# The first batch of a key phase: modulation columns ahead, the second batch's norm two units earlier, and two weights' lower parts on VectorE

## The chip, the cores and the metric

One core of a Trainium2 chip runs the whole program. The metric is the device time of one execution in microseconds (us); lower is better. The five engines that appear are TensorE (PE in the profile; its weight loads are PEld), VectorE (DVE), ScalarE (ACT), GpSimd (POOL) and SyncE (SP), which here only issues DMAs.

## The reference, cut to what matters

A transformer block with adaptive layer norm: an attention with random softmax features (Performer), then a feed-forward net with two LoRA experts. Only the parts that the change touches are spelled out.

```python
mod = (silu(c) @ wmod).reshape(8, 6, 1, 256)        # sa, ca, ga, sb, cb, gb
h = layernorm(x) * (1 + ca) + sa                     # x: 8 batches x 512 tokens x 256
q, k, v = h @ Wq, h @ Wk, h @ Wv                     # 16 heads of 64
# keys: features of one global maximum
dd   = einsum('bhnd,md->bhnm', dn * k, P)            # dn = 64 ** -0.25, P: 64 x 64
diag = 0.5 * dn * dn * sum(k * k, -1)
kp   = ratio * (exp(dd - diag - max(dd)) + EPS)
# queries the same with a maximum per row; out = qp (kp^T v) / (qp . sum kp)
x = x + ga * (out @ Wo + bo)
# second half: h = layernorm(x) * (1 + cb) + sb; x = x + gb * two experts of relu(h wi + lora) wo
```

## The kernel before, in words

Large matrices are held as two float16 parts: the upper part (HI) is the value rounded, the lower part (LO) what is left of it after HI is subtracted. A product is the sum of three of the part products (`PARTS`). Usually ScalarE writes HI and GpSimd writes LO with a subtraction (`lower`, L473, one line for all of them, so rows are told apart by the tile's name); in the first batch VectorE writes the LO of the key weights (`key_weight_lo`, L1372) and of the folded weights (`fold_lo`, L1379).

The program has two phases. The **key phase** goes over eight batches: `keys(b, par, has_u, has_next)` exists once on each engine. Batch 0 is written out with `has_u` false, batches 1 to 6 run in a loop, and batch 7 is written out. A batch has eight units s = 0 to 7. In one unit TensorE multiplies h by the key weights (6 matmuls of 512 columns), then by the folded weights `wkp_s` = Wk P (6 more), both L638. ScalarE squares the first product (L1078). VectorE sums the squares (L1386), takes the maximum (L1390), and writes the shifted scores (L1394). Batch 0 has beside this the one-time work: the fold of Wk with P (TensorE, L696), the modulation columns (L689), the second modulation columns and gate rows behind the last unit (L689, L715), and the upper and lower parts of the late weights, six pieces k = 0 to 5 of 128x1024: two of the query weights wq, two of the first feed-forward weights wi, two of the second, wo2 (`late_weight(k)`). ScalarE's unit s makes piece s - 1 in two passes (L1113 scales in place, L1115 writes HI), GpSimd writes LO. The pieces of wq and wi lie in the buffer `kexp`, so the first key exponential waits until four of them are lowered (w_lo at 6 with the two key weights).

The norm of batch b + 1 is made during batch b: statistics on VectorE (`ln_stats`, L1344 to L1355), the power on GpSimd (`ln_power`, L477), `ln_apply` on VectorE (four TENSOR_SCALARs, L1362), then two groups of transposes on TensorE behind units 4 and 5 (`transpose_x`, L630), a HI and a float copy of h for each on ScalarE (`h_copy`, L1068, L1069), and LO on GpSimd (`h_lower`). For batch 0 the same steps stand at the start of the program. In batch 0, `ln_stats` of batch 1 stands behind VectorE's unit 2 and `ln_apply` behind unit 3.

Nothing is scheduled by a planner: each engine runs its own list in the order in which the code writes it, and semaphores (`wait_ge`, `then_inc`) tie the lists. SyncE issues every DMA in one list too. Rings that matter: TensorE's key product of unit n needs the square of n - 2, its score product needs the scores of unit n - 4 written, ScalarE's square of n needs the sum of squares of n - 2.

## Time and profile before

| | |
|---|---|
| Median of 3 runs | 908.73 us (907.48 to 909.66) |
| The profiled execution | 907.77 us |
| Its span, first to last instruction | 906.0 us |
| TensorE busy | 825.4 us (91%) |
| VectorE busy | 640.7 us (71%) |
| ScalarE busy | 481.0 us (53%) |
| GpSimd busy | 484.3 us (53%) |
| Granted TensorE clock, mean | 0.957 |

How to read it: the busy times are of one profiled execution, and each is a union over the instructions of one engine. The granted clock is a share of full speed: 1.00 is 2.4 GHz and 0.50 is 1.2 GHz. The page cuts the span into 40 slices of 22.65 us; the first digits of its line for TensorE are 4, 6, 9, 9. A row of the timeline gives start, length, engine, line, operation and tile; behind it in brackets stands the idle time in front and what ended it. "x4" is four instructions run together. A stretch's row in the table of stretches gives busy times of PE, PEld, DVE, ACT and POOL, each with its count.

### The profile page before, as it was taken

The numbers are of one execution on the slowest core, as the hardware profiler recorded it, in microseconds if no ns is written. First come the engines' busy times: TensorE is split into PE (matmuls) and PEld (weight loads), VectorE is DVE, ScalarE is ACT, GpSimd is POOL, SyncE is SP. The second block draws the span as 40 slices with busy tenths as digits, with TensorE's granted clock in tenths as the row PEclk, the third lists the DMA queues.
The fourth block names the chain that finished last, engine by engine and source line by source line (L and its number), as shares of the span: only waits on it lengthen the run. The fifth ranks groups of instructions, "written<-read, shape, count | busy, mean of one in ns | idle before, by whom it ended". The sixth has DMA issues, their size and how long they took to land.

```text
span 906.0 us, 17600 instructions
## 1 busy us (share of the span) xinstructions
PE 825.4 (91%) x6217; PEld 523.3 (58%) x6217; DVE 640.7 (71%) x1345; ACT 481.0 (53%) x803; POOL 484.3 (53%) x393
## 2 busy tenths in 40 slices
PE   4699999999999979958599999999999999997876
PEld 3244555645456446735458658577586685773734
DVE  4856556374563964585798998998989989897412
ACT  3464636456364544342484683865837838557152
POOL 3553425243252323254587585886866868867222
PEclk9889999999999999868799999999999999999979
DMA  8500000000000000122141340432502404224000
GB/s 303 170 23 24 1 24 24 0 23 0 23 0 23 1 1 1 25 39 76 23 98 33 76 107 13 88 81 50 118 19 68 104 12 108 60 59 98 1 30 24
DMA packets 82717, 46.41 MB, mean 51 GB/s; under 512 B 71826, under 2 KB 75994, under 8 KB 82674
## 3 DMA queue, kind: packets, MB, share of 16 engines
q1 hardware_dynamic: 82674, 45.84, 20.1%
q8 instruction: 26, 0.43, 0.2%
q14 instruction: 17, 0.14, 0.1%
HBM read 24.79 MB, written 4.25 MB: 32 GB/s over the span
## 4 chain that ended last, share of the span: by engine, by line
PE 34%; issue 23%; POOL 21%; DVE 15%; ACT 5%; DMA 1%; POOLq 0%; DVEq 0%; SPq 0%; ACTq 0%
PE bank L638 8%; PE bank L654 6%; POOL kexp L473 6%; POOL w L473 4%; POOL work L535 3%; PE bank L904 3%; DVE xhat L1362 3%; POOL xhat L473 3%; PE bank L806 2%; PE bank L856 2%; PE bank L886 2%; POOL rstd L477 2%; PE bank L871 1%; POOL wkp_s L473 1%; PE bank L630 1%
## 5 line engine op out<-in xcount | busy, mean ns | idle before, releaser
L473 POOL TENSOR_TENSOR kexp<-scores,kexp 128x1024 f16<-128x1024 f32 x32 | 69.9, 2185 | 116.7 <-ACT kexp L1088 116.7
L473 POOL TENSOR_TENSOR wkp_s<-sq_f,wkp_s 128x512 f16<-128x512 f32 x64 | 82.5, 1290 | 82.4 <-DVE wkp_s L1544 82.4
L1386 DVE TENSOR_REDUCE kdg<-sq_f 128x8 f32<-128x512 f32 x64 | 43.8, 684 | 90.8 <-ACT sq_f L1078 90.8
L806 PE MATMUL bank<-hT,wq_s 128*128 (+1 forms) x384 | 100.8, 403 | 0.0
L638 PE MATMUL bank<-wk_s,hT 128*128 128x512 f16 x384 | 96.3, 388 | 3.8 <-issue 3.8
L886 PE MATMUL bank<-xhat,wi_s 128*128 128x512 f16 x384 | 95.3, 385 | 4.0 <-DVE wk_s L1644 2.6
L473 POOL TENSOR_TENSOR kexp<-wk_s,kexp 128x512 f16<-128x512 f32 x64 | 76.4, 1203 | 36.3 <-ACT kexp L1192 36.3
L638 PE MATMUL bank<-wkp_s,hT 128*128 128x512 f16 x384 | 95.5, 386 | 0.0
L904 PE MATMUL bank<-wo_s,kexp 128*128 128x256 f16 x768 | 89.8, 275 | 1.5 <-DVE wk_s L1644 1.5
L654 PE MATMUL bank<-kexp,xhat 128*128 128x512 f16 x384 | 89.0, 379 | 1.6 <-POOL kexp L473 0.9
L856 PE MATMUL bank<-featT,scores 128*128 128x256 f16 x768 | 87.7, 272 | 2.3 <-DVE wk_s L1644 2.2
L904 PEld LDWEIGHTS bank<-wo_s,kexp 128*128 128x128 f16 x768 | 75.1, 99 | 11.7 <-DVE wk_s L1644 1.8
L856 PEld LDWEIGHTS bank<-featT,scores 128*128 128x128 f16 x768 | 74.3, 98 | 12.8 <-DVE wk_s L1644 2.7
L535 POOL TENSOR_TENSOR work<-work,qrec 128x512 f32<-128x512 f32 x64 | 69.8, 1091 | 20.0 <-DVE qrec L1583 20.0
L473 POOL TENSOR_TENSOR w<-work,w 128x512 f16<-128x512 f32 x64 | 73.5, 1154 | 4.8 <-ACT w L1158 4.8
L1142 ACT ACTIVATE wkp_s<-bank 128x512 f16<-128x512 f32 x64 | 37.9, 592 | 68.6 <-PE bank L806 62.4
L1158 ACT ACTIVATE w<-work 128x512 f16<-128x512 f32 x64 | 40.1, 626 | 62.8 <-POOL work L535 62.1
L1095 ACT ACTIVATE featT<-bank,ca_cur 128x512 f32<-128x512 f32 x32 | 22.0, 687 | 94.1 <-PE bank L654 94.1
L1644 DVE SCALAR_TENSOR_TENSOR wk_s<-bank,val_pair,wk_s 128x512 f32<-128x512 f32 x64 | 47.5, 742 | 25.8 <-ACT bank L1186 21.7
L638 PEld LDWEIGHTS bank<-wkp_s,hT 128*128 (+1 forms) x384 | 38.3, 100 | 47.1 <-issue 3.3
L638 PEld LDWEIGHTS bank<-wk_s,hT 128*128 (+1 forms) x384 | 38.1, 100 | 47.1 <-issue 8.1
L654 PEld LDWEIGHTS bank<-kexp,xhat 128*128 128x128 f16 x384 | 36.9, 98 | 47.7 <-POOL kexp L473 3.8
(171 smaller groups left out, 1694.4 us busy)
## 6 DMA issues: line engine op xcount, KB each, us to landing
x_in<-in_L_attn_x SPq DMA_DIRECT2D x16, 512.0 KB, 3.4
out_x<-xhat SPq DMA_DIRECT2D x8, 512.0 KB
work<-k_scratch SPq DMA_DIRECT2D x7, 512.0 KB, 3.9
scores<-w SPq DMA_TRANSPOSE x128, 2.5
row_a<-rows_scratch SPq DMA_DIRECT2D x8, 256.0 KB, 3.4
hT<-in_wk_t SPq DMA_DIRECT2D x1, 1024.0 KB, 6.2
featT<-in_L_attn_Wk SPq DMA_DIRECT2D x1, 1024.0 KB, 8.7
kexp<-in_L_attn_Wq SPq DMA_DIRECT2D x1, 1024.0 KB, 7.9
```

The lines of the kernel that those rows point to most:

```text
L473: return pool.tensor_tensor(out, value, hi, ALU.subtract)
L535: pool.tensor_tensor(heads(qk[p % 2]), heads(qk[p % 2]), qrec[p % 2][:, :].unsqueeze(2).to_broadcast([P, 2 * TC, M]), ALU.mult).then_inc(s ...
L638: op = pe.matmul(dst[:, :], hT[:, b, st, c, j * P:(j + 1) * P], w[:, mv, c, half * T:(half + 1) * T], start=(a == 0 and c == 0), stop=(a = ...
L654: op = pe.matmul(bank[KF_BANK][:, :], xhat2[par][:, st, j, c * P:(c + 1) * P], kx[:, mv, j, T * half:T * (half + 1)], start=(a == 0 and j ...
L806: op = pe.matmul(bank[PROJ_BANKS[p % 2]][:, :], wq_s[:, st, c, p * P:(p + 1) * P], hT[:, b, mv, c, :], start=(a == 0 and c == 0), stop=(a ...
L856: op = pe.matmul(bank[Y_BANKS[k]][:, (j % 2) * D:(j % 2 + 1) * D], attw[:, st, p, j * P:(j + 1) * P], g_s[:, mv, p, :], start=(p == 0 and ...
L886: pe.matmul(dst[:, :], wi_s[:, st, c, u * P:(u + 1) * P], h2T[:, mv, c, :], start=(a == 0 and c == 0), stop=False)
L904: op = pe.matmul(bank[OUT_BANKS[j // 2]][:, (j % 2) * D:(j % 2 + 1) * D], relu_sum[:, st, f, j * P:(j + 1) * P], wo2_s[:, mv, f, :], start ...
L1142: act.activation(proj[p % 2][:, HI, :], bank[PROJ_BANKS[p % 2]][:, :], ACT.Copy, scale=1.0 / W_UP).then_inc(s_hi, 1)
L1158: act.activation(w2[p % 2][:, HI, :], qk[p % 2], ACT.Copy).then_inc(s_wh, 1)
L1386: dve.tensor_reduce(kdg[s % 2][:, :], heads(sq_f[s % 2][:, :]), AX.X, ALU.add).then_inc(s_kdg, 1)
L1644: dve.scalar_tensor_tensor(out=sum_f[f % 2], in0=bank[FFN_BANKS[f % 3]][:, :], scalar=val_pair[:, 0:1], in1=relu0[f % 2], op0=ALU.mult, op ...
```

## The change: what it does

Four edits, all in and ahead of batch 0 of the key phase; the later batches and the query phase have the same instructions in the same order.

1. The first 512 columns of wmod are loaded ahead of wkT. TensorE does the modulation columns first, then both groups of transposes, then both halves of the fold. ScalarE makes the h copies, key weight 0, fold 0, key weight 1, fold 1; VectorE the same order, with h's two lower parts (`first_h_lo`) in front, which GpSimd had before.
2. `ln_stats` and `ln_apply` of batch 1 stand behind units 0 and 1 (in batches with `has_u` they stay behind 2 and 3).
3. The lower parts of the two query pieces (k = 0, 1) are VectorE's, behind units 2 and 3; ScalarE writes their HI in one pass from the unscaled source.
4. GpSimd waits for batch 1's xhat and for both query pieces, then lowers wi, wi, h 0, h 1, wo2, wo2 (before: wq, wq, wi, wi, wo2, h 0, wo2, h 1).

```diff
             sp.dma_start(pfeat_f[DH:P, M:P], pT).then_inc(s_pre, 16)
+            sp.dma_start(wmod_s[:, :, 0:2 * D], ...).then_inc(s_wmod[0], 16)
             sp.dma_start(wkT_f, wkT.rearrange("(a p) d -> p a d", p=P)).then_inc(s_wkT, 16)
-            sp.dma_start(wmod_s[:, :, 0:2 * D], ...).then_inc(s_wmod[0], 16)
...
                 else:
                     ln_power(b + 1)
-                    for k in range(6):
+                    pool.wait_ge(s_xhat, b + 2)
+                    pool.wait_ge(w_lo, 4)
+                    for k in range(2, 6):
                         src, hi, lo, _ = late_weight(k)
                         pool.wait_ge(w_hi, k + 3)
                         lower(lo, src, hi).then_inc(w_lo, 1)
-                        if k >= 4:
-                            h_lower(b + 1, k - 4, hT_of(b + 1))
+                        if k == 3:
+                            h_lower(b + 1, 0, hT_of(b + 1))
+                            h_lower(b + 1, 1, hT_of(b + 1))
 
             ln_power(0)
-            h_lower(0, 0, hT_of(0))
-            h_lower(0, 1, hT_of(0))
...
+            pe.wait_ge(p_dve, 3)
+            pe.wait_ge(s_wmod[0], 16)
+            mod_columns((0, 1, 2, 3), 5)
+            pe.wait_ge(c_pool, 2)
+            pe.wait_ge(s_xhat, 1)
+            transpose_x(0, bank[6])
+            transpose_x(1, bank[7])
             pe.wait_ge(p_pf, 1)
             pe.wait_ge(s_wkT, 16)
             fold(0)
-            pe.wait_ge(p_dve, 3)
-            pe.wait_ge(s_wmod[0], 16)
-            mod_columns((0, 1, 2, 3), 5)
             fold(1)
...
-                        act.activation(src, src, ACT.Copy, scale=W_UP).then_inc(w_up, 1)
-                        act.wait_ge(w_up, s)
-                        act.activation(hi, src, ACT.Copy).then_inc(w_hi, 1)
+                        if s < 3:
+                            act.activation(hi, src, ACT.Copy, scale=W_UP).then_inc(w_hi, 1)
+                        else:
+                            act.activation(src, src, ACT.Copy, scale=W_UP).then_inc(w_up, 1)
+                            act.wait_ge(w_up, s - 2)
+                            act.activation(hi, src, ACT.Copy).then_inc(w_hi, 1)
...
-            fold_hi(0)
             h_copy(0, 0, hT_of(0), bank[6], first=True)
             h_copy(0, 1, hT_of(0), bank[7], first=True)
             key_weight_hi(0)
+            fold_hi(0)
+            key_weight_hi(1)
             fold_hi(1)
-            key_weight_hi(1)
...
+            def first_h_lo(c):
+                dve.wait_ge(s_hh, 2 * c + 2)
+                dve.tensor_tensor(hT[:, 0, LO, c, :], h_f[:, c, :], hT[:, 0, HI, c, :], ALU.subtract).then_inc(s_hT, 1)
+
+            def query_weight_lo(k):
+                src, hi, lo, _ = late_weight(k)
+                dve.wait_ge(w_hi, k + 3)
+                dve.scalar_tensor_tensor(out=lo, in0=src, scalar=W_UP, in1=hi, op0=ALU.mult, op1=ALU.subtract).then_inc(w_lo, 1)
+
-            fold_lo(0)
             mod_columns(0, 5)
             dve.tensor_copy(mod_cur[:, :], modT[:, 0, 0:4]).then_inc(s_modc, 1)
+            first_h_lo(0)
+            first_h_lo(1)
             key_weight_lo(0)
+            fold_lo(0)
+            key_weight_lo(1)
             fold_lo(1)
-            key_weight_lo(1)
...
-                    if has_next and s == 2:
+                    if has_next and s == (2 if has_u else 0):
                         dve.wait_ge(s_x, 16 * (b + 2))
                         ln_stats(b + 1, x_in, modT[:, b + 1, 0:4])
-                    if has_next and s == 3:
+                    if has_next and s == (3 if has_u else 1):
                         dve.wait_ge(s_xl, b + 1)
                         ln_apply(b + 1, x_in)
+                    if not has_u and s in (2, 3):
+                        query_weight_lo(s - 2)
```

What stands in a row now, at three places. TensorE from the start of the program to the first unit, before (xhat is the normed x, silu_c with hT are the modulation columns, pfeat_f with hT the fold, since wmod and wkT lie in hT's later batches):

```order
L630 MATMUL bank<-ident,xhat 128x128 [waits xhat_ready,pool_constants_ready]
L630 MATMUL bank<-ident,xhat 128x128 x7
L696 MATMUL bank<-pfeat_f,hT 128x128 [waits wkT_loaded,pfeat_steps]
L696 MATMUL bank<-pfeat_f,hT 128x128 x7
L689 MATMUL bank<-silu_c,hT 128x8 [waits wmod_part0_loaded,silu_steps]
L689 MATMUL bank<-silu_c,hT 128x8 x7
L696 MATMUL bank<-pfeat_f,hT 128x128 x8
L638 MATMUL bank<-wk_s,hT 128x512 [waits fold_lo,weight_lo,hT_ready]
```

and after:

```order
L685 MATMUL bank<-silu_c,hT 128x8 [waits wmod_part0_loaded,silu_steps]
L685 MATMUL bank<-silu_c,hT 128x8 x7
L631 MATMUL bank<-ident,xhat 128x128 [waits xhat_ready,pool_constants_ready]
L631 MATMUL bank<-ident,xhat 128x128 x7
L692 MATMUL bank<-pfeat_f,hT 128x128 [waits wkT_loaded,pfeat_steps]
L692 MATMUL bank<-pfeat_f,hT 128x128 x15
```

The modulation columns moved from between the two halves of the fold to the front.

VectorE in batch 0 from the last instruction of unit 2, before (each unit is kdg, mx, scores; stats to var_eps is `ln_stats`, xhat `ln_apply`):

```order
L1394 SCALAR_TENSOR_TENSOR scores<-bank,kdg 128x512 [waits key_diag]
L1344 BN_STATS stats<-x_in 128x6 [waits x_loaded]
L1344 BN_STATS stats<-x_in 128x6 x3
L1350 COPY mod_cur<-modT 128x4 [waits stats_done,hT_hi]
L1352 BN_AGGR meanvar<-stats 128x2 x4
L1355 TENSOR_SCALAR var_eps<-meanvar 128x4 [waits aggregated]
L1386 TENSOR_REDUCE kdg<-sq_f 128x8 [waits key_square]
L1390 TENSOR_REDUCE mx<-bank 128x8 [waits key_scores_mm]
L1394 SCALAR_TENSOR_TENSOR scores<-bank,kdg 128x512 [waits key_diag]
L1362 TENSOR_SCALAR xhat<-x_in,meanvar,rstd 128x256 [waits rstd_ready,hT_mm,xhat_lo]
L1362 TENSOR_SCALAR xhat<-x_in,meanvar,rstd 128x256 x3
```

and after, from the last instruction of unit 0:

```order
L1397 SCALAR_TENSOR_TENSOR scores<-bank,kdg 128x512 [waits key_diag]
L1347 BN_STATS stats<-x_in 128x6 [waits x_loaded]
L1347 BN_STATS stats<-x_in 128x6 x3
L1353 COPY mod_cur<-modT 128x4 [waits stats_done,hT_hi]
L1355 BN_AGGR meanvar<-stats 128x2 x4
L1358 TENSOR_SCALAR var_eps<-meanvar 128x4 [waits aggregated]
L1389 TENSOR_REDUCE kdg<-sq_f 128x8 [waits key_square]
L1393 TENSOR_REDUCE mx<-bank 128x8 [waits key_scores_mm]
L1397 SCALAR_TENSOR_TENSOR scores<-bank,kdg 128x512 [waits key_diag]
L1365 TENSOR_SCALAR xhat<-x_in,meanvar,rstd 128x256 [waits rstd_ready,hT_mm,xhat_lo]
L1365 TENSOR_SCALAR xhat<-x_in,meanvar,rstd 128x256 x3
```

The statistics moved from behind unit 2 to behind unit 0, the apply from behind unit 3 to behind unit 1. Behind unit 2 now stands a query piece, and another behind unit 3.

GpSimd from the first norm's power (rstd) to the end of its batch 0, before (wq_s, wi_s, wo_s are the late pieces, wo_s being wo2; the first hT pair is batch 0, the later ones batch 1):

```order
L477 TENSOR_TENSOR rstd<-var_eps,neg_half 128x4 [waits variance_ready]
L473 TENSOR_TENSOR hT<-h_f,hT 128x512 [waits hT_hi] x2
L473 TENSOR_TENSOR xhat<-xhat 128x1024 [waits xhat_hi]
L477 TENSOR_TENSOR rstd<-var_eps,neg_half 128x4 [waits variance_ready]
L473 TENSOR_TENSOR wq_s<-kexp,wq_s 128x1024 [waits weight_hi] x2
L473 TENSOR_TENSOR wi_s<-kexp,wi_s 128x1024 [waits weight_hi] x2
L473 TENSOR_TENSOR wo_s<-featT,wo_s 128x1024 [waits weight_hi]
L473 TENSOR_TENSOR hT<-h_f,hT 128x512 [waits hT_hi]
L473 TENSOR_TENSOR wo_s<-featT,wo_s 128x1024 [waits weight_hi]
L473 TENSOR_TENSOR hT<-h_f,hT 128x512 [waits hT_hi]
```

and after:

```order
L477 TENSOR_TENSOR rstd<-var_eps,neg_half 128x4 [waits variance_ready]
L473 TENSOR_TENSOR xhat<-xhat 128x1024 [waits xhat_hi]
L477 TENSOR_TENSOR rstd<-var_eps,neg_half 128x4 [waits variance_ready]
L473 TENSOR_TENSOR wi_s<-kexp,wi_s 128x1024 [waits weight_hi,weight_lo,xhat_ready]
L473 TENSOR_TENSOR wi_s<-kexp,wi_s 128x1024 [waits weight_hi]
L473 TENSOR_TENSOR hT<-h_f,hT 128x512 [waits hT_hi] x2
L473 TENSOR_TENSOR wo_s<-featT,wo_s 128x1024 [waits weight_hi] x2
```

Its first two h parts and the query pieces are gone, the first wi piece has three waits, and batch 1's h parts stand between wi and wo2.

## Rows read from the trace of the kernel before

**Rows 1.** Table of stretches: start:end, length, busy time per engine, clock, DMA share, GB/s.

```profile
8.76:11.60 2.84, 2.84 (x14) 2.84 (x15) 0.00 (x0) 0.00 (x0) 0.00 (x0) 1.00 1.04 410
36.00:44.00 8.00, 0.04 (x1) 0.00 (x0) 8.00 (x6) 1.38 (x2) 7.83 (x4) 0.69 0.45 158
18.70:25.40 6.70, 4.91 (x12) 1.81 (x13) 5.12 (x8) 2.84 (x5) 2.60 (x2) 0.50 0.53 189
39.20:49.30 10.10, 5.27 (x15) 2.45 (x16) 7.25 (x7) 2.99 (x4) 4.63 (x3) 0.50 0.17 60
59.60:62.90 3.30, 3.30 (x9) 0.86 (x8) 0.54 (x1) 0.79 (x1) 2.12 (x1) 0.50 0.00 0
```

**Rows 2.** Timeline about the hold (start, length, engine, line), last L1362's min/median/max ns.

```profile
35.96 8.02 DVE L1362 TENSOR_SCALAR xhat<-x_in,meanvar,rstd 128x256 f32<-128x256 f32 x4
...
39.54 4.29 POOL L473 TENSOR_TENSOR wi_s<-kexp,wi_s 128x1024 f16<-128x1024 f32 x2
...
44.03 1.12 PE L630 MATMUL bank<-ident,xhat 128*128 128x128 f32 x4 [8.00 <-DVE xhat L1362]
...
L1362 DVE TENSOR_SCALAR xhat<-x_in,meanvar,rstd x32: 399/403/2205, 7.2 to 270.4; 128x256 f32<-128x256 f32 x32
```

**Rows 3.** Chain of waits behind the first batch: start, length, what.

```profile
79.08 2.59 PE bank L638 x12
```

**Rows 4.** Timeline of the start: TensorE, then ScalarE, then VectorE.

```profile
8.76 1.94 PE L630 MATMUL bank<-ident,xhat 128*128 128x128 f32 x8 [8.76 <-DVE xhat L1362]
10.49 2.58 PE L696 MATMUL bank<-pfeat_f,hT 128*128 128x128 f32 x16
12.90 1.85 PE L689 MATMUL bank<-silu_c,hT 128*128 128x8 f32 x16
14.61 2.03 PE L696 MATMUL bank<-pfeat_f,hT 128*128 128x128 f32 x16
...
20.49 2.72 PE L638 MATMUL bank<-wk_s,hT 128*128 128x512 f16 x6 [3.85 <-issue]
...
15.29 0.78 ACT L1068 ACTIVATE hT<-bank,mod_cur 128x512 f16<-128x512 f32 x1 [1.59 <-DVE mod_cur L1448]
...
17.96 1.06 ACT L1055 ACTIVATE wk_s<-featT 128x1024 f16<-128x1024 f32 x1
...
19.05 1.33 DVE L1372 SCALAR_TENSOR_TENSOR wk_s<-featT,wk_s 128x1024 f16<-128x1024 f32 x1 [3.80 <-ACT wk_s L1055]
...
21.51 1.21 DVE L1372 SCALAR_TENSOR_TENSOR wk_s<-featT,wk_s 128x1024 f16<-128x1024 f32 x1
```

**Rows 5.** SyncE's issues, then the DMA view: KB each, us from issue to landing.

```profile
3.25 0.59 SPq L349 DMA_DIRECT2D hT<-in_wk_t  x1
...
4.50 0.47 SPq L351 DMA_DIRECT2D featT<-in_L_attn_Wk  x1
...
hT<-in_wk_t SPq DMA_DIRECT2D x1, 1024.0 KB, 6.2
featT<-in_L_attn_Wk SPq DMA_DIRECT2D x1, 1024.0 KB, 8.7
```

**Rows 6.** Timeline of units 3 to 7: ScalarE's squares, then VectorE.

```profile
32.19 0.60 ACT L1078 ACTIVATE sq_f<-bank 128x512 f32<-128x512 f32 x1
...
51.69 0.59 ACT L1078 ACTIVATE sq_f<-bank 128x512 f32<-128x512 f32 x1
...
54.23 0.60 ACT L1078 ACTIVATE sq_f<-bank 128x512 f32<-128x512 f32 x1
...
32.10 1.40 DVE L1344 BATCH_NORM_STATS2 stats<-x_in 128x6 f32<-128x256 f32 x4
...
56.74 0.21 DVE L1399 TENSOR_REDUCE bmax<-mx 128x1 f32<-128x64 f32 x1
```

**Rows 7.** Timeline of TensorE at the end of the first batch.

```profile
57.33 1.85 PE L689 MATMUL bank<-silu_c,hT 128*128 128x8 f32 x16
...
62.19 1.85 PE L638 MATMUL bank<-wk_s,hT 128*128 128x512 f16 x6
```

More of the change, by code:

```diff
@@ L348, in _ @@
             sp.dma_start(pfeat_f[DH:P, M:P], pT).then_inc(s_pre, 16)
+            sp.dma_start(wmod_s[:, :, 0:2 * D], wmod.rearrange("(c p) n -> p c n", p=P)[:, :, 0:2 * D]).then_inc(s_wmod[0], 16)
             sp.dma_start(wkT_f, wkT.rearrange("(a p) d -> p a d", p=P)).then_inc(s_wkT, 16)
-            sp.dma_start(wmod_s[:, :, 0:2 * D], wmod.rearrange("(c p) n -> p c n", p=P)[:, :, 0:2 * D]).then_inc(s_wmod[0], 16)
             sp.dma_start(wk_f[:, :, :], wk.rearrange("(c p) n -> p c n", p=P)).then_inc(s_wk, 16)
@@ L678, in contexts @@
                 op.then_inc(s_cx, 1)
-            pe.wait_ge(c_pool, 2)
-            pe.wait_ge(s_xhat, 1)
-            transpose_x(0, bank[6])
-            transpose_x(1, bank[7])
             def mod_columns(chunks, to):
```

## The prediction, made before the changed kernel was run

> **What bounds the kernel now.** I read the slices of the page first: TensorE is at 9 nearly everywhere except in the first slices, so only the first batch has time to give. Then the table of stretches for those slices: from 36.0 to 44.0 us TensorE is busy 0.04 us of 8.00 while VectorE and GpSimd are both full [rows 1]. The timeline names the two: four TENSOR_SCALARs of the second batch's norm (L1362) last 8.02 us from 35.96, and GpSimd's weight subtractions run beside them without a gap: the second pair takes 4.29 us from 39.54, ending at 43.83, just ahead of the norm. One such TENSOR_SCALAR takes 399 ns at its least and 2205 ns at its most, which is one GpSimd subtraction (4.29 / 2). So each of the four waited for one subtraction. TensorE's transposes then start at 44.03, after 8.00 us of waiting for xhat [rows 2]. The same table shows the second price: TensorE is granted 0.50 from 18.7 to 25.4 us, 39.2 to 49.3 and 59.6 to 62.9, the first two after idle stretches, the third after idling and the 8-column mod products; 4.91, 5.27 and 3.30 us of busy time lie in them [rows 1]. Half of each is lost where TensorE is the bound. Behind the first batch the chain is a train of 2.59 us blocks of TensorE [rows 3], so what the first batch gains stays gained.
>
> **The start.** Before, TensorE does transposes at 8.76, the first fold at 10.49, the mod columns at 12.90, the second fold at 14.61; ScalarE's copies of h wait for the mod columns until 15.29 and its first key weight comes at 17.96. VectorE lowers it at 19.05, and TensorE's first unit starts at 20.49 [rows 4].
> After, the mod columns go first. Their transfer now takes the place of wkT's, issued at 3.25. wkT, twice as large, landed 6.2 us after issue, at 9.45 [rows 5]. Bounds of the landing are thus half of that after issue, 6.35, and 9.45; my value is 8.0, about the middle. The key weights come behind the same bytes as before, 4.50 + 8.7 = 13.2 us [rows 5]. How fast are 16 mod matmuls there? At 12.90 they took 1.71 us (to 14.61). But the first work of TensorE went slower than that: the first 16 fold matmuls took 2.41 us from 10.49, though part of them was past the start, the second 16 are 2.03 us with their modelled end [rows 4]. I take half pace, 3.4 us; bounds 1.7 and 3.4. By the clock row alone, which grants 1.00 from 8.76 to 11.60 [rows 1], it would be 1.7. The Trainium skill (TensorE: Matmul & The Clock Gate, Part 1: The HAM clock gate) says that the default state is throttled and activity releases it, which would make them half as fast; by this rule, the trace's durations agree and its clock row does not.
> Sum: mod columns 8.0 to 11.4; first transpose group 0.85 (half of 10.49 - 8.76), so ScalarE starts the h copies at 12.3; four copies take 17.96 - 15.29 = 2.67, so the first key weight starts at 14.9 (it landed at 13.2). From there to VectorE's lowering 19.05 - 17.96 = 1.09, then this and the two fold parts 21.51 - 19.05 = 2.46, then 0.15: TensorE's first unit at 18.6 against 20.49: **1.9 us earlier**. The two h subtractions that VectorE takes over (about 0.7 us each, as 1.21 for twice the elements with its fixed part) run while it waits for the key weight: nothing. The folds follow the transposes from 13.1 and take 2.41 and 2.03: they are done at 15.5 and 17.5. ScalarE wants them at about 15.9 and 18.0, so their cover is only 0.4 us, and what they are later than that goes into the start. Unit 1 wants the second lowered weight and fold, near 18.45 + 1.21 + 1.2 = 20.9, and TensorE comes to it at 18.6 + 2.59 = 21.2: hidden by 0.3.
>
> **The first batch.** The norm's statistics stand behind unit 0, its apply behind unit 1. x of the second batch is there: its load is issued once the first xhat is ready, near 8.6, and even with the key weights' 8.7 us to landing it would be there by 17.3. Statistics cost 1.40 us [rows 6] and with the small steps about 2.1; apply, with GpSimd waiting, 4 x 0.4 less overlap, about 1.4 to 1.6 instead of 8.02. It is then done at about 29, ahead of TensorE's transposes at about 32: **no stall**. If GpSimd were in a subtraction there, each of the four could cost up to 2.2; the xhat one ends about 24, and the weights wait for the apply.
> What is late next? Not TensorE. ScalarE has, from the square of unit 3 on, per unit one square and two weight passes: 54.23 - 51.69 = 2.54 us, just TensorE's pace of 2.59 [rows 3, 6], and in two units two more h copies, 1.34 each (half of 2.67). From that square to the last one: 4 x 2.59 + 2 x 1.34 = 13.0; from the last square to the batch maximum 56.74 - 54.23 = 2.51. Together 15.55.
> The square of unit 3: before 32.19 - 20.49 = 11.7 after the first unit's start [rows 4, 6], of which 4.91 / 2 = 2.45 is the low clock [rows 1]. After, TensorE idles about 1 us, not 3.85, before unit 0, so I take the full clock: 9.25. Batch maximum at 18.6 + 9.25 + 15.55 = 43.4, against 56.74: **13.3 us earlier**. VectorE checked against it: its weights and folds end at about 21, small copies 0.8, eight units of 3 x 0.62 (the 2.51 us less the square's own 0.64, over three steps), statistics 2.1, apply 1.5, two query weights. A query weight is unmeasured there; its nearest are L1372's, 1.21 and 1.33 us [rows 4]. I take 1.3. Sum 21 + 0.8 + 14.9 + 2.1 + 1.5 + 2.6 = 42.9, so VectorE has only 0.5 us of slack, and little more work there would make it the bound. Were both held by a GpSimd subtraction as the applies were, they would take 2.2 each, 1.8 more in all, of which 1.3 would show; GpSimd's wait for both of them speaks against it, so this is only the upper bound.
> GpSimd waits for those until about 35.5 and has behind the wait two weights (2.15 each), the two h parts (half the elements, about 1.1 each) and two weights: 35.5 + 4.3 + 2.2 = 42.0 for h, in time for batch 1, and 46.3 for all, ahead of its next work about 47 (key exponential of batch 0, which needs only the first two). If this cover went, batch 1 would be late by what GpSimd is late. ScalarE saves one pass of 1.06 in units 1 and 2, off the path. SP's late weight (issued once the key weights are lowered) comes some 3 us earlier: no cost.
>
> **The end of the batch.** Now TensorE finishes at 18.6 + 8 x 2.59 + 0.9 of transposes (half of the 1.73 us from 8.76 to 10.49) = 40.2 and waits for the maximum till 43.6: 3.4 us. Then come the mod columns (57.33) and gates, to the first unit at 62.19 [rows 7]. The clock fell within these before already [rows 1]; now it will fall earlier. Bounds: nothing, or the mod columns at half pace (1.7) and another 3.3 us low behind them (1.65), 3.4 in all. I take 1.0, nearer to nothing since the gates are already low. **Net 13.3 - 1.0 = 12.3 us.**
> The profiled execution took 907.77 us for its span of 906.0; less 12.3 it is 895.5. The median of the three runs is 908.73, 0.96 above; I forecast from it: 896.4.
>
> **Rivals.**
> *The clock takes part back.* Unit 0 stays at 1.2 GHz, as it did after 3.85 us of idling [rows 1, 4]: 2.45 us, so 898.9; with the full 3.4 at the end, 901.2. For it: the mod columns give TensorE little to do at the start, and the wait at the end is longer. Against: the idle stretch before unit 0 shrinks to about 1 us.
> *The start gains next to nothing.* The mod transfer lands at its upper bound, 9.45, 1.45 later than in my sum, and everything to unit 0 with it: 20.05. That leaves 0.45 of the 1.9, and 12.3 - 1.45 = 10.8 in all, so 897.9; if wkT too then comes late enough to uncover the folds by 1 us, 898.9. For it: the three loads of 2.5 MB share the queues. Against: its bytes come first now, and they are half of wkT's.
> *The change doesn't do what it says*: apply is held by something else than GpSimd, by transfers, whose share was 0.45 in the hold. Then only the start counts, under the added wait at the end: 1.9 - 1.0, so 907.8. Against: from 39.2 the share is 0.17 and the hold went on, and it stopped with GpSimd's last subtraction [rows 1, 2].
> *Slower.* The low clock is not left in the first batch: eight units of 5.18 instead of 2.59. TensorE becomes the bound and the maximum comes at 18.6 + 41.4 + 1.7 of transposes + 1.3 of VectorE's last steps = 63.0, 6.3 us later than before: 915.0. It decides from the seventh low unit on (13.3 + 3.4 of slack over 2.59). Against: both earlier low stretches ended within 5.3 us of busy time [rows 1].
>
> **How the numbers follow.** The forecast has 0.6, with its own range 893.5 to 898.5. The clock rival 0.2, the start rival 0.13, the one without effect 0.04, slower 0.03. The range of 8 in 10 is 893.5 to 900.5: it takes in the third case and most of the second; its lower end is mod columns at full pace (1.7 earlier) and no loss at the end (1.0). A measurement of this kernel tells about 0.2%, 1.8 us, from no change: faster 0.93, same 0.04, slower 0.03.
>
> **What would show it.** In the changed profile: transposes of batch 1 with no wait for xhat, the four applies near 0.4 us each; first unit near 18.6 (above 20.5: the start is wrong); ScalarE without idle time from the square of unit 3 to that of unit 7; the batch maximum near 43.4; a wait of some 3.4 us of TensorE for it; unit 0 at full clock. The forecast is wrong if the applies are still above 1 us, or if GpSimd's h part for batch 1 releases TensorE's first unit of it.

## The result, and the profile after

| | before | after |
|---|---|---|
| Median, us | 908.11 (907.25 to 909.66, 4 runs) | 894.93 (893.49 to 896.48, 4 runs) |
| Ratio to before, 95% interval | | 0.9853 (0.9825 to 0.9881) |
| The profiled execution / its span, us | 907.77 / 906.0 | 895.14 / 893.4 |
| Granted TensorE clock, mean | 0.957 | 0.969 |
| Batch maximum of batch 0, VectorE | 56.74 | 43.51 |
| First unit of batch 1, TensorE | 62.19 | 50.83 |
| Maximum of batch 7, TensorE | 324.33 | 313.03 |
| From there to the end of the span | 581.7 | 580.4 |

The change gains 13.2 us in the medians and 12.6 in the profiled executions; 12.3 was forecast. Of the 12.6, 11.3 come from the key phase, which was to give all 12.3, and 1.3 from the query phase, which was to give nothing.

The start. The timeline of the changed kernel, TensorE, then ScalarE, then VectorE; beside it [rows 4]. A row is start, length, engine, line, operation; in brackets the idle time ahead and what ended it:

```profile
8.06 3.55 PE L685 MATMUL bank<-silu_c,hT 128*128 128x8 f32 x16 [8.06 <-DMA hT<-in_wmod]
11.46 1.95 PE L631 MATMUL bank<-ident,xhat 128*128 128x128 f32 x8
13.20 5.19 PE L692 MATMUL bank<-pfeat_f,hT 128*128 128x128 f32 x32
18.99 1.46 PE L639 MATMUL bank<-wk_s,hT 128*128 128x512 f16 x6 [0.60 <-DVE wkp_s L1382]
...
12.66 0.78 ACT L1068 ACTIVATE hT<-bank,mod_cur 128x512 f16<-128x512 f32 x1 [8.06 <-PE bank L631]
...
15.32 1.06 ACT L1055 ACTIVATE wk_s<-featT 128x1024 f16<-128x1024 f32 x1
...
16.42 1.22 DVE L1375 SCALAR_TENSOR_TENSOR wk_s<-featT,wk_s 128x1024 f16<-128x1024 f32 x1 [0.25 <-ACT wk_s L1055]
```

TensorE idles 0.60 us ahead of the first unit, not 3.85, and the unit takes 1.46 us for six matmuls, not 2.72. ScalarE goes from one h copy to the next and into the key weights without a gap; the fold ends at 18.39.

The norm and the weights, VectorE and GpSimd; beside them [rows 2, 6]:

```profile
27.49 1.38 DVE L1365 TENSOR_SCALAR xhat<-x_in,meanvar,rstd 128x256 f32<-128x256 f32 x4
...
30.57 1.22 DVE L1457 SCALAR_TENSOR_TENSOR wq_s<-kexp,wq_s 128x1024 f16<-128x1024 f32 x1
...
34.85 4.23 POOL L473 TENSOR_TENSOR wi_s<-kexp,wi_s 128x1024 f16<-128x1024 f32 x2 [7.97 <-DVE wq_s L1457]
39.04 2.27 POOL L473 TENSOR_TENSOR hT<-h_f,hT 128x512 f16<-128x512 f32 x2
41.27 4.20 POOL L473 TENSOR_TENSOR wo_s<-featT,wo_s 128x1024 f16<-128x1024 f32 x2
```

Four applies take 1.38 us where they took 8.02, and GpSimd stands idle for 7.97 us until VectorE has lowered the second query piece.

The end of the batch. ScalarE's first and last square of the stretch, VectorE's maximum, TensorE; beside them [rows 6, 7]:

```profile
28.25 0.60 ACT L1078 ACTIVATE sq_f<-bank 128x512 f32<-128x512 f32 x1 [1.05 <-PE bank L639]
...
41.09 0.58 ACT L1078 ACTIVATE sq_f<-bank 128x512 f32<-128x512 f32 x1
...
43.51 0.21 DVE L1402 TENSOR_REDUCE bmax<-mx 128x1 f32<-128x64 f32 x1
...
43.77 0.80 PE L710 MATMUL bank<-ident,bmax 128*128 128x128 f32 x2 [3.02 <-DVE bmax L1402]
44.36 3.42 PE L685 MATMUL bank<-silu_c,hT 128*128 128x8 f32 x16
47.71 3.19 PE L715 MATMUL bank<-hT,silu_c 128*8 128x256 f32 x8
50.83 1.47 PE L639 MATMUL bank<-wk_s,hT 128*128 128x512 f16 x6
```

Between the squares ScalarE has no idle row, while VectorE stands idle for 0.90 and 0.64 us ahead of the sums of squares of units 6 and 7. TensorE waits 3.02 us for the maximum, and after it the mod columns take 3.42 us, where 1.85 stood before. The table of stretches (columns as in [rows 1]) says why:

```profile
40.80:43.70 2.90, 0.00 (x0) 0.00 (x0) 2.26 (x5) 0.87 (x2) 2.90 (x3) 0.97 0.00 0
43.80:50.20 6.40, 6.40 (x24) 4.67 (x25) 0.77 (x5) 2.20 (x2) 3.79 (x2) 0.50 0.00 0
50.60:60.00 9.40, 9.40 (x45) 4.22 (x44) 7.21 (x13) 7.49 (x9) 6.41 (x3) 1.00 0.01 3
```

The clock is at 1.2 GHz for 6.40 us from the end of the idle stretch, over nothing but the maximum, the mod columns and the gates.

### The profile page after: what moved, and what is told of

Read it like the earlier page. It is cut to its first block, busy times and chain, and to the rows that moved or that the text cites. A ratio compares the mean times of both kernels' runs of the same rounds, so it can differ in the third digit from the quotient of the medians.

```text
span 893.4 us, 17599 instructions
## 1 busy us (share of the span) xinstructions
PE 821.2 (92%) x6217; PEld 525.6 (59%) x6217; DVE 637.2 (71%) x1349; ACT 478.0 (54%) x801; POOL 477.7 (53%) x389
## 4 chain that ended last, share of the span: by engine, by line
PE 32%; issue 23%; POOL 21%; DVE 16%; ACT 4%; DMA 1%; SPq 1%; POOLq 0%; DVEq 0%; ACTq 0%
PE bank L655 6%; PE bank L639 6%; POOL kexp L473 6%; POOL w L473 4%; POOL work L536 3%; PE bank L904 3%; POOL xhat L473 3%; DVE xhat L1365 2%; PE bank L856 2%; PE bank L806 2%; PE bank L886 2%; POOL rstd L477 2%; PE bank L677 2%; PE bank L871 1%; POOL wkp_s L473 1%
## 5 line engine op out<-in xcount | busy, mean ns | idle before, releaser
L806 PE MATMUL bank<-hT,wq_s 128*128 (+1 forms) x384 | 97.9, 394 | 0.1
L639 PE MATMUL bank<-wk_s,hT 128*128 128x512 f16 x384 | 93.3, 379 | 0.6 <-DVE wkp_s L1382 0.6
L639 PE MATMUL bank<-wkp_s,hT 128*128 128x512 f16 x384 | 93.3, 379 | 0.0
L1586 DVE SCALAR_TENSOR_TENSOR work<-qexp,work 128x512 f32<-128x512 f32 x64 | 50.9, 795 | 19.4 <-DMA work<-k_scratch 8.8
```

The costliest lines, as they stand in the source:

```text
L639: op = pe.matmul(dst[:, :], hT[:, b, st, c, j * P:(j + 1) * P], w[:, mv, c, half * T:(half + 1) * T], start=(a == 0 and c == 0), stop=(a = ...
L806: op = pe.matmul(bank[PROJ_BANKS[p % 2]][:, :], wq_s[:, st, c, p * P:(p + 1) * P], hT[:, b, mv, c, :], start=(a == 0 and c == 0), stop=(a ...
L1586: dve.scalar_tensor_tensor(out=qk[p % 2].rearrange("p (a b) -> p a b", b=P), in0=qexp[p % 2][:, :, :], scalar=EPS, in1=k_row[:, p * P:(p + ...
```

## The experiments

Four theories were open. First, start and norm move are two gains that add up. Second, the norm was slow because GpSimd held it. Third, VectorE's two query pieces were needed, and nearly made VectorE the bound. Fourth, half pace, at the start and at the end, costs time that can be had back. (The letters A, B and C in the expectations are their own, and mean something else in each.)

Experiments 1 to 4, 5 to 8 and 9 to 11 ran on three chips, on which the kernel before had medians of 908.07, 908.66 and 907.01 us. A ratio compares with the kernel before on the same chip; a difference to the changed kernel's 894.93 us (where the kernel before had 908.11) can be off by as much as these medians differ.

### 1. The start alone

The kernel before with edit 1:

```diff
+sp.dma_start(wmod_s[:, :, 0:2 * D], ...)
 sp.dma_start(wkT_f, ...)
-sp.dma_start(wmod_s[:, :, 0:2 * D], ...)
...
+mod_columns((0, 1, 2, 3), 5)
 transpose_x(0, bank[6]); transpose_x(1, bank[7])
 fold(0)
-mod_columns((0, 1, 2, 3), 5)
 fold(1)
```

> The kernel before with the changed start alone (mod columns first, h copies ahead of the folds, VectorE lowers the first h); norm and late weights as before. Theory A, the norm's apply is held by GpSimd's subtractions, and this hold is the larger part: the first unit starts near 19.0 and runs at full clock, so the square of unit 3 comes 3.9 us earlier, but the four applies still last about 8 us and TensorE still waits as long; about 904.2 us. Theory B, the start is what gained: under 898 us.

904.44 us (903.04 to 905.38, 10 runs), ratio 0.9968 (0.9946 to 0.9991). Its four applies still stand beside GpSimd's subtractions:

```profile
31.55 8.02 DVE L1359 TENSOR_SCALAR xhat<-x_in,meanvar,rstd 128x256 f32<-128x256 f32 x4
...
35.13 4.29 POOL L473 TENSOR_TENSOR wi_s<-kexp,wi_s 128x1024 f16<-128x1024 f32 x2
```

The maximum comes at 51.81, 4.9 us earlier, and batch 1's first unit at 58.96, 3.2 earlier: here too the mod columns after the maximum went slower (3.11 us). The start is worth 3.6 us in the medians, more than its own 2.0 (18.52 against 20.49), because unit 0 is no longer at 1.2 GHz: its six matmuls take 1.46 us instead of 2.72. The kernel before spread from 904.08 to 913.24 us on that chip, with five of 22 runs at 904.3 or below, so the place in the profile is the better measure: batch 7's maximum comes at 321.24 instead of 324.33, 3.1 earlier.

### 2. The norm move alone

The changed kernel with edit 1 undone (the diff above, reversed).

> The changed kernel with the start of the kernel before (folds and mod columns in the old order, GpSimd lowers the first h). Theory A: first unit at 20.5 at half clock, no hold, batch maximum near 47.4 instead of 56.7, and the low clock at the end takes 1.8 back: about 900.6 us, so that the two parts add up. Theory B: over 904.

899.49 us (898.70 to 900.73, 7 runs), ratio 0.9912 (0.9883 to 0.9940): 8.6 us. The applies take 1.38 us, the first unit starts at 21.19 at half pace (0.7 later than in the kernel before, since the first fold took 3.27 us instead of 2.58), the maximum is at 48.52. 3.6 and 8.6 make 12.2, against 13.2 for both together: they add up within the spread of the runs. The places agree better: batch 7's maximum is at 316.35, 8.0 earlier than before, and 3.1 and 8.0 make 11.1 against the 11.3 of the changed kernel.

### 3. One wait and nothing else

The kernel before, GpSimd's weights behind batch 1's xhat:

```diff
+pool.wait_ge(s_xhat, b + 2)
 for k in range(6):
     src, hi, lo, _ = late_weight(k)
```

> The kernel before with one line more: GpSimd waits for the second batch's normed x before it lowers the late weights. Theory A: the four applies last 1.4 us, the hold is gone; GpSimd's weights and h parts then end near 52.6, where TensorE wants them (52.8), so about 901 us. Rival: the hold comes from the transfers under way or from VectorE itself; the applies still last 8 us and GpSimd's later work makes it slower than before, over 910. Second rival: GpSimd's list becomes the bound, 903 to 906.

902.26 us (897.19 to 903.02, 10 runs), ratio 0.9933 (0.9908 to 0.9958). The norm is where it always was, with no instruction moved:

```profile
33.64 1.37 DVE L1363 TENSOR_SCALAR xhat<-x_in,meanvar,rstd 128x256 f32<-128x256 f32 x4
...
35.09 4.23 POOL L473 TENSOR_TENSOR wq_s<-kexp,wq_s 128x1024 f16<-128x1024 f32 x2 [2.06 <-DVE xhat L1363]
```

8.02 us became 1.37 by taking GpSimd away, so the second theory is shown: it was GpSimd that held VectorE. By the medians norm_only is another 2.8 us faster (899.49 against 902.26), but that is not a clean price of moving the norm ahead, as the next lines show.

Eight of the ten runs lie between 901.74 and 903.02, two at 897.19 and 897.65, and the second is the profiled one. In it TensorE idles 3.84 us ahead of unit 0, as it does in norm_only, and yet keeps its clock. Its batch 7's maximum comes at 315.03, 1.3 earlier than norm_only's. The same stretch of both, wait_only first:

```profile
20.60:26.00 5.40, 5.39 (x26) 2.45 (x26) 5.40 (x11) 2.36 (x4) 2.13 (x1) 1.00 0.38 121
```

```profile
21.20:26.00 4.80, 4.80 (x12) 1.76 (x13) 3.67 (x7) 1.04 (x2) 1.90 (x1) 0.50 0.26 66
```

26 matmuls in 5.4 us against 12 in 4.8. An idle stretch of the same length was followed by half pace in norm_only's profile and by full pace in wait_only's. The eight slower runs of wait_only had a mean granted clock of 0.960, the two fast ones 0.964 and 0.966; where in the program they lost it was not profiled.

### 4. The query pieces back on GpSimd

The changed kernel without edit 3:

```diff
-pool.wait_ge(w_lo, 4)
-for k in range(2, 6):
+for k in range(6):
...
-if not has_u and s in (2, 3):
-    query_weight_lo(s - 2)
```

ScalarE makes their HI in two passes again, as in the kernel before.

> The changed kernel with the query weights' lower parts on GpSimd again (ScalarE in two passes), behind the wait for the second batch's normed x. Theory A: VectorE's relief and GpSimd's load both hide beside ScalarE's chain; GpSimd ends near 44.3; the same as the changed kernel, 894.9 within 0.7. Rival, the work moved to VectorE is needed: 2 to 4 us slower.

895.99 us (895.25 to 896.81, 4 runs), ratio 0.9869 (0.9816 to 0.9922). The maximum comes at 43.54 against 43.51, batch 7's at 312.99 against 313.03, the end of the span 1.6 later, all of that in the query phase. That is a little outside the 0.7 expected. So the first half of the third theory is wrong: VectorE's help in the first batch brings nothing there. GpSimd would have been in time by itself:

```profile
28.97 4.23 POOL L473 TENSOR_TENSOR wq_s<-kexp,wq_s 128x1024 f16<-128x1024 f32 x2 [2.06 <-DVE xhat L1361]
33.16 4.23 POOL L473 TENSOR_TENSOR wi_s<-kexp,wi_s 128x1024 f16<-128x1024 f32 x2
...
39.89 4.21 POOL L473 TENSOR_TENSOR wo_s<-featT,wo_s 128x1024 f16<-128x1024 f32 x2
```

### 5. GpSimd does not wait for the query pieces

The changed kernel; VectorE's two pieces count on a semaphore of their own:

```diff
-pool.wait_ge(w_lo, 4)
...
-    ... .then_inc(w_lo, 1)
+    ... .then_inc(w_ql, 1)
```

> The changed kernel, but GpSimd no longer waits for VectorE's two query weights (their count is on a semaphore of its own), so its subtractions from about 31 us on run beside the second of them at 33.5. If an instruction of VectorE with two SBUF inputs is held by a GpSimd subtraction as the applies were: the second query weight lasts up to 2.2 us instead of 1.22, or waits a whole subtraction, and 895 to 896.5 us. If only the norm's kind of instruction is held: both last 1.22 and the time is that of the changed kernel, 894.9.

895.35 us (892.89 to 898.24, 4 runs), ratio 0.9843 (0.9793 to 0.9894): no difference from the changed kernel. Now VectorE's pieces run beside a GpSimd subtraction:

```profile
30.65 2.76 POOL L474 TENSOR_TENSOR wi_s<-kexp,wi_s 128x1024 f16<-128x1024 f32 x1 [4.14 <-ACT wi_s L1119]
33.36 3.13 POOL L474 TENSOR_TENSOR wi_s<-kexp,wi_s 128x1024 f16<-128x1024 f32 x1
...
30.20 1.22 DVE L1459 SCALAR_TENSOR_TENSOR wq_s<-kexp,wq_s 128x1024 f16<-128x1024 f32 x1
33.12 1.37 DVE L1459 SCALAR_TENSOR_TENSOR wq_s<-kexp,wq_s 128x1024 f16<-128x1024 f32 x1
```

Each subtraction, 2.12 us by itself (4.23 / 2), begins while a piece runs and is longer by about what is left of it: the first piece ends at 31.42, 0.77 after 30.65, and 0.64 are added; the second ends at 34.49, 1.13 after 33.36, and 1.01 are added. The second piece itself begins 0.29 us before the first subtraction ends and is 0.15 longer. Whoever begins second waits for about the other's end. So it was with the applies before the change: the first began at 35.96, 1.49 us before a subtraction that started at 35.32 (2.13 us) ended, and took 1.64 us, 1.24 more than 0.40; the other three took 2.20 each, a whole subtraction and little more [rows 2]. The Trainium skill (SBUF — State Buffer, the section on who interferes with whom) describes the port pair that the two engines share as an exclusive lock: the one that starts first has it for its whole instruction. These rows agree with it to within 0.25 us.

### 6. The gates ahead of the maximum

The changed kernel:

```diff
-max_row(b)
 if not has_u:
     pe.wait_ge(s_wmod[1], 16)
     pe.wait_ge(s_hh, 4 * (b + 1) + 4)
     mod_columns((6, 7, 8, 9), KM_BANK)
     gate_rows()
+max_row(b)
```

> The changed kernel with the second mod columns and the gate rows ahead of the batch maximum's matmul on TensorE, into its 3.0 us wait. Theory: idle time and low clock are both on the path there; the products take 1.8 + 1.8 us at full clock inside the wait, the first unit of batch 1 starts near 45 instead of 50.8; 889.4 us. Rival: the key exponentials' chain over ScalarE and GpSimd to the first features absorbs it: not under 893.

891.66 us (891.35 to 892.22, 4 runs), ratio 0.9802 (0.9759 to 0.9845): 3.3 us below the changed kernel.

```profile
40.25 1.85 PE L685 MATMUL bank<-silu_c,hT 128*128 128x8 f32 x16
42.03 1.89 PE L715 MATMUL bank<-hT,silu_c 128*8 128x256 f32 x8
43.85 0.49 PE L710 MATMUL bank<-ident,bmax 128*128 128x128 f32 x2
44.17 1.46 PE L639 MATMUL bank<-wk_s,hT 128*128 128x512 f16 x6
...
60.27 1.04 PE L655 MATMUL bank<-kexp,xhat 128*128 128x512 f16 x4 [1.25 <-POOL kexp L473]
```

The work fills the wait exactly, both groups go at full pace, and batch 1 starts 6.7 us earlier. At batch 1's maximum 5.3 us of these are left, and as much at batch 7's: the features have to wait 1.25 us for GpSimd's lower part of the key exponential, which hangs on the maximum and not on the gates. My expectation had carried the 6.7 through to the end. 0.34 of the 5.3 are not the reordering's: here the transfer of the first mod columns landed that much earlier (their products start at 7.72 instead of 8.06), and all of the first batch with it. A further 1.8 us are lost in the query phase (582.2 against 580.4).

### 7. Idle matmuls in the wait

The changed kernel, 13 matmuls whose result is not used ahead of the maximum. They only keep TensorE busy:

```diff
+if not has_u:
+    for _ in range(13):
+        pe.matmul(bank[KF_BANK][:, :], ident16[:, :], wk_s[:, HI, 0, 0:T], start=True, stop=True)
 max_row(b)
```

> The changed kernel with 13 matmuls of 512 columns whose result nobody reads, in TensorE's wait for the batch maximum. They do no useful work, so only the clock differs. If the clock alone costs there: mod columns 1.7 instead of 3.35 us and gates 1.8 instead of 3.1, batch 1 3.0 us earlier, 891.9 us. If the clock doesn't follow the idling: the same as the changed kernel, 894.9.

892.38 us (891.94 to 894.70, 4 runs), ratio 0.9807 (0.9764 to 0.9850).

```profile
44.17 1.85 PE L685 MATMUL bank<-silu_c,hT 128*128 128x8 f32 x16
45.95 3.25 PE L715 MATMUL bank<-hT,silu_c 128*8 128x256 f32 x8
49.13 1.74 PE L639 MATMUL bank<-wk_s,hT 128*128 128x512 f16 x6
```

The mod columns keep full pace (1.85 against 3.42), the gates behind them still lose theirs: the clock is 1.00 to 46.0 and 0.50 from 46.5. The first unit of batch 1 starts 1.7 us earlier, batch 7's maximum comes 1.4 earlier. This alone does not show that the wait of 3 us is what slowed the mod columns, for two kernels with the same wait and nothing in it kept nearly full pace too. Their rows, of norm_only first, then of warm_start (experiment 8):

```profile
48.79 0.49 PE L713 MATMUL bank<-ident,bmax 128*128 128x128 f32 x2 [3.03 <-DVE bmax L1405]
49.11 1.86 PE L692 MATMUL bank<-silu_c,hT 128*128 128x8 f32 x16
...
42.37 1.95 PE L686 MATMUL bank<-silu_c,hT 128*128 128x8 f32 x16
```

From the maximum's matmul to batch 1's first unit it is 5.19 us in the kernel before and 5.29 here, 5.56 in norm_only and in warm_start, 6.31 in experiment 4 and 7.06 in the changed kernel, the last four all behind a wait of 3.0 us. Filled this way, the wait costs less than in any kernel that idles for 3.0 us; but the same wait is followed by anything from 5.56 to 7.06, and what decides that was not settled.

### 8. Idle matmuls at the start

The changed kernel; VectorE sets a buffer that is not yet in use to 1.0, TensorE multiplies it 14 times while the first transfers run:

```diff
+pe.wait_ge(c_warm, 1)
+for _ in range(14):
+    pe.matmul(bank[0][:, :], xhat2[0][:, HI, 0, 0:P], xhat2[0][:, HI, 0:2, :], start=True, stop=True)
 pe.wait_ge(p_dve, 3)
 pe.wait_ge(s_wmod[0], 16)
 mod_columns((0, 1, 2, 3), 5)
```

> The changed kernel with 14 matmuls of 512 columns whose result nobody reads ahead of the mod columns, from about 1.6 us on. Theory, TensorE starts at half pace whatever the clock row shows: the mod columns then take 1.75 us instead of 3.55 and the first unit starts 1.8 us earlier, near 17.2; 893.1 us. Rival: the pace of the mod columns comes from the transfers or from code loading, they keep 3.5 us: 894.9.

893.41 us (892.24 to 893.91, 4 runs), ratio 0.9822 (0.9779 to 0.9865).

```profile
1.47 5.63 PE L698 MATMUL bank<-xhat 128*128 128x512 f16 x14 [1.47 <-DVE xhat L1425]
8.00 1.92 PE L686 MATMUL bank<-silu_c,hT 128*128 128x8 f32 x16 [0.90 <-DMA hT<-in_wmod]
```

The same 16 products start at the same time and take 1.92 us instead of 3.55. The first unit starts at 17.26 and the maximum is at 41.78, 1.7 us earlier each. Batch 1's first unit starts at 47.61, 3.2 earlier, since here the mod columns behind the maximum took 1.95 us; that part is not the start's. The clock fell again once the products were through: it is 1.00 from 7.9 to 9.8 us and 0.52 from 9.8 to 11.4, and the eight transposes behind them take 1.90 us, hardly less than the 1.95 of the changed kernel.

### 9. Both together

Experiments 6 and 8 in one kernel.

> The changed kernel with the second mod columns and the gates ahead of the maximum (gates_first, 891.66 us) and 14 filling matmuls ahead of the first mod columns (warm_start). A, the two add up: the first unit starts 1.7 us earlier (17.26 in warm_start against 18.99), all of it reaches the end: about 890.0 us. B, the first batch is 1.7 us earlier but the chain of the key exponentials, which already absorbed 1.4 of gates_first's 6.7 us, absorbs this too: 891.7. The key phase decides, since the query phase by itself differs by about 1 us from kernel to kernel: batch 7's maximum at 306.0 by A, at 307.7 by B.

889.85 us (888.58 to 893.75, 5 runs), ratio 0.9811 (0.9790 to 0.9832), 17.2 us below the kernel before of the same chip (907.01). Batch 7's maximum comes at 305.93, where the expectation's A said 306.0 and its B 307.7: the two gains add up in the key phase. (The mod products start at 7.40 here and at 7.72 in experiment 6; these 0.3 us of the 1.8 between the two come from the landing.) The profiled execution is the slowest of the five all the same, since its query phase takes 586.1 us. TensorE's four stretches of 38 us behind the maximum of batch 7 (columns: stretch, length, TensorE busy, clock, DMA share, GB/s), this kernel first, then the changed one:

```profile
305.90:343.90 38.00, 30.76 (x317) 0.91 0.00 1
343.90:381.90 38.00, 32.21 (x223) 0.73 0.11 22
381.90:419.90 38.00, 26.43 (x223) 0.79 0.26 61
419.90:457.90 38.00, 30.73 (x215) 0.90 0.24 49
```

```profile
313.00:351.00 38.00, 30.76 (x294) 0.91 0.00 1
351.00:389.00 38.00, 29.97 (x263) 0.87 0.15 28
389.00:427.00 38.00, 26.04 (x230) 0.89 0.25 60
427.00:465.00 38.00, 32.53 (x239) 0.88 0.34 76
```

The same instructions get 0.73 and 0.79 here and 0.87 and 0.89 there. Because of this spread the times alone do not tell this kernel from experiment 6's, whose ratio was 0.9802; the position of batch 7's maximum does. Either is faster than both kernels of the case. Experiment 6's median is 3.3 us below the changed kernel's and this one's 5.1, on chips where the kernel before was 0.6 slower and 1.1 faster than beside the changed kernel, so about 3.8 and 4.0 against it; the ratios, 0.9802 and 0.9811 against 0.9853, have intervals that overlap with the changed kernel's.

### 10 and 11. Lighter ScalarE, with and without VectorE's query pieces

The changed kernel with one ScalarE pass for each of the four late weights that had two (one_pass), and experiment 4's with one for each of the six (one_pass_gpsimd). Both leave out the scaling of the source from which GpSimd then subtracts, so their output is wrong; they only show what the pass costs:

```diff
-act.activation(src, src, ACT.Copy, scale=W_UP).then_inc(w_up, 1)
-act.wait_ge(w_up, s - 2)
-act.activation(hi, src, ACT.Copy).then_inc(w_hi, 1)
+act.activation(hi, src, ACT.Copy, scale=W_UP).then_inc(w_hi, 1)
```

> The changed kernel, in which ScalarE takes one pass instead of two for each of the four late weights (their lower parts are then differences from an unscaled source, so part of the output's arithmetic is left out). It takes 4 x 1.06 = 4.2 us of ScalarE out of the first batch, all behind unit 3's square. A, the prediction's budget (ScalarE bounds the first batch, VectorE 0.5 us behind): the batch maximum comes only some 0.5 us earlier, at 43.0, with VectorE then without idle time. B, ScalarE bounds alone and VectorE has room: TensorE's pace of 2.59 sets the squares, the last one at 28.25 + 4 x 2.59 = 38.6, the maximum at 41.0. C, ScalarE is not the bound: 43.5 as now. The total time by A 894.9, by B about 894 (the clock may take what is left), by C 895.1; the place is read from the trace.

> As one_pass, with the two query weights' lower parts on GpSimd again, so that VectorE is rid of 2 x 1.22 us in the first batch too (lower parts of all six late weights are left out as to their scaling). A: VectorE was the next bound, so now the maximum comes at 41.0 to 41.3, some 1.7 us earlier than in one_pass. B: VectorE had room already, the maximum at 41.0 in both. C: 43.5 in both. The total time follows the maximum by at most 2 us of one_pass's.

892.70 us (891.77 to 894.61, 4 runs), ratio 0.9853 (0.9829 to 0.9878), and 892.50 (889.93 to 892.84, 4 runs), ratio 0.9835 (0.9809 to 0.9862). The last square and the maximum, one_pass first:

```profile
18.27 1.46 PE L639 MATMUL bank<-wk_s,hT 128*128 128x512 f16 x6 [0.26 <-DVE wkp_s L1380]
...
38.77 0.60 ACT L1078 ACTIVATE sq_f<-bank 128x512 f32<-128x512 f32 x1 [1.00 <-PE bank L639]
...
41.27 0.21 DVE L1400 TENSOR_REDUCE bmax<-mx 128x1 f32<-128x64 f32 x1
```

```profile
39.47 0.69 DVE L1383 TENSOR_REDUCE kdg<-sq_f 128x8 f32<-128x512 f32 x1 [0.64 <-ACT sq_f L1077]
```

In one_pass ScalarE now waits 1.00 us for TensorE ahead of the last square, and VectorE has no idle row from 15.71 to the maximum. With the query pieces off VectorE it waits 0.64 us for that square, and the maximum still starts at 41.3. So the second half of the third theory is wrong too, and of the expectations A fell and B held in its mechanism: ScalarE alone bounded the first batch, and behind it comes TensorE's pace. The transfer of the mod columns landed at 7.2 in one_pass instead of 7.9 and the first unit came 0.72 us earlier; of the 2.24 us by which the maximum is earlier, 1.5 are the lighter ScalarE, of 4.2 us taken from it. B had 2.5, because its last square at 38.6 left out TensorE's two groups of transposes, 0.87 us: 28.25 less the 0.72, four times 2.59 and 0.87 make 38.76, and it came at 38.77.

## Why the prediction came out as it did

The time fell within 1.5 us of the forecast (894.93 against 896.4), for the reason that was put first. By its steps:

- **The hold.** Right, and shown by one wait (experiment 3). The applies were to take 1.4 to 1.6 us and be done at about 29; they took 1.38 and were done at 28.87. The rival in which the change does not do what it says is out.
- **The landing and the mod columns.** 8.0 and 3.4 us were put; 7.93 and 3.55 came. The rival in which the transfer lands at 9.45 is out. I had gone by the first fold's 2.41 us and not by the clock row of 1.00; experiment 8 shows that this was right. The Trainium skill (TensorE: Matmul & The Clock Gate, Part 1: The HAM clock gate) has the clock throttled by default and released by activity: by this rule the products had to be slow at 8.06 and fast behind a busy stretch, and 3.55 against 1.92 us agree.
- **The start.** A miss of size: 1.5 us instead of 1.9. h copies 12.66 (12.3), first key weight 15.32 (14.9), first unit 18.99 (18.6): everything is 0.36 to 0.42 late, and it is so from the transposes on. From the first transpose to the first copy it took 1.20 us (11.46 to 12.66) where I had 0.85, half the distance between the starts of the transposes and the fold in the kernel before. That was half pace already (experiment 9's eight transposes take 1.07 us in all), so the clock is not what I missed: a distance between starts leaves out the end of the last matmul and the way to the copy. The folds took 5.19 us instead of 2.41 + 2.03, their first part still near half pace (12 matmuls from 13.2 to 15.5, 23 from 15.5 to 18.3), and ended at 18.39 instead of 17.5; this used up their cover of 0.4 us but was not what decided.
- **Unit 0 at full clock, and the way to unit 3's square.** Right: 9.26 us from the first unit (9.25). The rival on this clock has not come, nor has the one in which the low clock is never left: the clock is 1.00 from 19.0 to 40.7.
- **ScalarE from there on.** Right, a little long: 12.84 us to the last square (13.0) and 2.42 to the maximum (2.51). This and the late start cancel: 43.51 against 43.4.
- **VectorE's slack.** A term of the wrong size: 0.5 us was put. In the changed kernel VectorE stood idle for 0.90 + 0.64 us ahead of the last two sums of squares, and with ScalarE lighter (one_pass) the maximum came 1.5 us earlier against the first unit with VectorE's work unchanged and no idle row left: its slack was 1.5. I had 0.62 us for each of 24 steps and 1.3 for a query piece; the rows follow each other by 0.60 and 1.13. The upper bound, 2.2 us for each piece beside a subtraction, did not come true either: it was 0 and 0.15 us (experiment 5), since the pieces began first or near the subtraction's end, and GpSimd lost the 1.6 us.
- **GpSimd.** Its weights were to start at 35.5, be done at 46.3 and hold nobody: 34.85, 45.47, and TensorE's first unit of batch 1 follows the gates without a gap.
- **The loss at the end.** The largest miss of the sum. I put 1.0 us, nearer to nothing than to the bound of 3.4. The maximum came 13.2 us earlier and batch 1's first unit 11.4: 1.9 lost. The mod columns went at half pace for their whole length (3.35 us from start to start, 1.77 before). Experiment 6, where the wait is gone, has no such loss. But in norm_only and warm_start the wait was the same 3.03 us and the mod columns took 1.86 and 1.95: the size of this term differs from kernel to kernel, and perhaps from execution to execution, and what decides it stays open.
- **The sum.** 12.3 was to come from the first batch alone; it gave 11.3. Without the query phase's 1.3 us the profiled execution would have been at 896.4, 0.9 above the 895.5 put for it. The eleven kernels and the two of the case have the same query phase, and it took between 580.4 and 586.1 us in their profiles; by the rows of experiment 9 it is the granted clock that differs. So the close agreement of the gains, 12.6 against 12.3, was luck: a miss of 1.0 in the key phase was made up by 1.3 that the forecast did not have. Why the clock falls differently there was not settled.

## What to carry to other kernels

Two engines that are both full, and an instruction whose longest time is that of one of the other engine's instructions, are a reason to put a wait in, not to move work: one line gave 5.8 us in the medians, where the norm's move and the wait give 8.6 together. Ask what a removed wait leaves behind; here it was 3 us of idle TensorE, behind which the changed kernel lost nearly 2 more to the clock (other kernels with the same wait lost less), and independent work in its place gave 3.3 us. And read the position of the last event of the changed phase, not the time alone, where phases that were not changed differ by a microsecond or more from one execution to the next.

## What the runs showed of the hardware that was not expected

- The clock row says 1.00 from 8.00 us on in the changed kernel, while 16 products take 3.55 us; behind 5.63 us of matmuls they take 1.92 (experiment 8). At the start of a program the durations tell the pace and the clock row does not.
- After 3.84 us of idling, unit 0 ran at 1.00 in one kernel's profile and at 0.50 in another's (experiments 3 and 2). After a wait of 3.03 us the 16 products of 8 columns took 1.86, 1.95, 2.54 or 3.42 us, by the kernel.
- Between VectorE and GpSimd the loss falls on the one that begins second and is what the other has left: 0.64 and 1.01 us on GpSimd in experiment 5, 1.24 us on the first apply before the change and 1.8 on the others (2205 ns instead of 399) [rows 2]. So a price read at one place (2.2 us) does not hold where the order of the starts is another.
